# Constant matmuls ahead of and behind the modulation matmuls, and the load of the parameters, in a fused adaLN block with a routed expert FFN

## What was changed

Eleven constant matmuls stand ahead of the modulation products in place of seven, and one behind them in place of three: 20 in all in place of 18. The load of `par` moves from ScalarE's queue (third there) to SyncE's queue (second there, ahead of `wproj`).

```diff
             sp.dma_start(xs[:, first, :], xv[:, first, :]).then_inc(S("x_first"), 16)
+            sp.dma_start(par[:], par_d).then_inc(S("par_loaded"), 16)
             sp.dma_start(wproj[:], wproj_d).then_inc(S("wproj_loaded"), 16)
...
-            idle_work(7)
+            idle_work(11)
             pe.wait_ge(S("wmod_loaded"), 16)
             pe.wait_ge(S("csilu_ready"), 1)
...
             m.then_inc(S("mods_ready"), 1)
-            idle_work(3)
+            idle_work(1)
             pe.wait_ge(S("ident_ready"), 1)
...
             act.dma_start(wmod[:], wmod_d).then_inc(S("wmod_loaded"), 16)
-            act.dma_start(par[:], par_d).then_inc(S("par_loaded"), 16)
             act.preload_act_table_set("natural_log_exp_and_others")
```

## What the kernel has to compute

```python
mod = (_silu(c) @ wmod).reshape(16, 6, 1, -1)       # c: 16 x 128, wmod: 128 x 768
sa, ca, ga, sb, cb, gb = (mod[:, n] for n in range(6))
ga = (2 * (ga >= 0) - 1) * maximum(abs(ga), 0.25)   # gb alike
h = layernorm(x) * (1 + ca) + sa                    # x: 16 x 256 x 128, f32
x = x + ga * attn(h)     # k, v, r: projections of h mixed with its row before
                         # (time_mix), a running max and sum over time
                         # (time_decay, time_first), sigmoid(r) * wkv @ Wo
h = layernorm(x) * (1 + cb) + sb
x = x + gb * ffn(h)      # logits = h @ gate_w; the two best experts, each
                         # (silu(h @ w1) * (h @ w3)) @ w2 by its weight
```

## Baseline

| | |
|---|---|
| time, median of 3 runs | 366.4 us (365.38 to 367.13) |
| profiled execution: time, span | 367.52 us, 365.7 us |
| mean granted clock | 0.934 |
| PE busy | 311.7 us (85%) |
| DVE busy | 262.4 us (72%) |
| ACT busy | 185.2 us (51%) |
| chain that ended last: PE, DVE, ACT, issue | 62%, 18%, 8%, 6% |
| constant matmuls (L529), whole kernel | 18 |

### One profiled run, no edit

The page is one execution under the profiler, slowest core; times in us unless marked ns, Lnnn a source line. Parts: engine busy times, 40 slices in busy tenths (PEclk is TensorE's granted clock), DMA queues, the critical chain, the costliest instruction groups (busy, mean ns, idle before and its releaser), DMA issues.

```text
span 365.7 us, 7578 instructions
## 1 busy us (share of the span) xinstructions
PE 311.7 (85%) x1785; PEld 240.9 (66%) x1786; DVE 262.4 (72%) x767; ACT 185.2 (51%) x361; POOL 151.8 (42%) x186
## 2 busy tenths in 40 slices
PE   6966777696686937898999999999999999999970
PEld 3524335363343534776888888888888888888860
DVE  4588997978899997695766556665666656587671
ACT  4386798878886663435333333333333333555540
POOL 2050002057647767664667433333333333333340
PEclk9998998768988768999999999999999999999996
DMA  7699206071185114112223314311111111344942
GB/s 260 181 245 411 73 0 110 6 137 52 44 150 126 52 45 100 54 53 58 60 81 97 88 44 121 84 54 43 43 43 48 53 44 45 103 141 123 282 148 57
DMA packets 29913, 36.22 MB, mean 99 GB/s; under 512 B 4877, under 2 KB 21937, under 8 KB 29760
## 3 DMA queue, kind: packets, MB, share of 16 engines
q1 hardware_dynamic: 22416, 18.47, 19.2%
q0 software_dynamic: 6624, 16.86, 16.7%
q10 hardware_dynamic: 848, 0.60, 0.5%
HBM read 24.27 MB, written 12.09 MB: 99 GB/s over the span
## 4 chain that ended last, share of the span: by engine, by line
PE 62%; DVE 18%; ACT 8%; issue 6%; DMA 3%; POOL 1%; DVEq 0%; ACTq 0%; POOLq 0%; SPq 0%
PE bank L733 17%; PE bank L716 8%; PE bank L717 8%; PE bank L718 8%; PE bank L725 8%; PE bank L666 2%; DVE bn L1038 2%; DVE pmax L1113 2%; PE bank L641 1%; DVE arena L1130 1%; DMA wmod<-in_wmod 1%; ACT xn L829 1%; PE bank L529 1%; PE bank L623 1%; PE bank L647 1%
## 5 line engine op out<-in xcount | busy, mean ns | idle before, releaser
L487 POOL DMA_INDIRECT choice_rows<-arena,X x71 | 69.7, 981 | 112.7 <-ACT arena L982 98.2
L733 PE MATMUL bank<-w,arena 128*128 x568 | 75.6, 276 | 1.8 <-DVE xTl L1386 1.0
L982 ACT ACTIVATE arena<-bank,X 128x128 f32<-128x128 f32 x71 | 26.1, 367 | 94.1 <-PE bank L733 94.1
L733 PEld LDWEIGHTS bank<-w,arena 128*128 128x128 f32 x568 | 69.0, 192 | 3.1 <-issue 3.0
L1384 DVE CAST xTh<-bank 128x128 fp32r<-128x128 f32 x71 | 20.7, 291 | 64.7 <-PE bank L666 63.5
L716 PE MATMUL bank<-w13h,xTh 128*128 x142 | 62.2, 438 | 1.5 <-DVE xTl L1386 1.5
L718 PE MATMUL bank<-w13h,xTl 128*128 x142 | 56.0, 395 | 0.0
L717 PE MATMUL bank<-w,xTh 128*128 x142 | 56.0, 394 | 0.0
L972 ACT ACTIVATE arena<-bank 128x512 f32<-128x512 f32 x71 | 42.3, 598 | 23.4 <-PE bank L718 23.4
L1393 DVE TENSOR_TENSOR arena<-arena,bank 128x512 f32<-128x512 f32 x71 | 48.2, 679 | 2.9 <-ACT arena L972 2.5
L725 PE MATMUL bank<-ident,arena 128*128 128x128 f32 x284 | 42.8, 273 | 2.1 <-DVE arena L1399 1.9
(11 more groups left out here) (187 smaller groups left out, 476.2 us busy)
## 6 DMA issues: line engine op xcount, KB each, us to landing
X<-expert_rows SPq DMA_DIRECT2D x71, 65.0 KB, 1.9
w13h<-in_w POOLq DMA_DIRECT2D x8, 512.0 KB, 13.4
w<-in_w POOLq DMA_DIRECT2D x8, 512.0 KB, 7.5
hrow<-choice_rows SPq DMA_DIRECT2D x7, 512.0 KB, 4.9
w<-in_w SPq DMA_DIRECT2D x1, 2048.0 KB, 12.5
out<-xs SPq DMA_DIRECT2D x7, 256.0 KB, 4.8
choice_rows<-arena,X POOLq DMA_INDIRECT x71, 2.4
expert_rows<-padrow SPq DMA_DIRECT2D x16, 65.0 KB, 3.9
```

The costliest lines, as they stand in the source:

```text
L487: pool.indirect_dma_start(y_d, bass.IndirectOffsetOnAxis(ap=X[b][:, C:C + 1].bitcast(U32), axis=0), yy[b][:], None, bounds_check=2 * TOKEN ...
L733: m = pe.matmul(pY, hhT[b % 2][:, k * P:(k + 1) * P], w2[:, bass.ds(off + k * P, P)], start=k == 0, stop=k == FB - 1)
```

## A guess before measuring

The prediction took the first 14 us to be bound by waits through TensorE's order. From 366.4 us it took 0.5 us for 365.9 us, and small gains elsewhere gave 365.7 us, range 363.0 to 367.5 us.

## Measured

New time over old: 0.9896, so faster.

The changed kernel takes 362.95 us (median of 7 runs, 361.3 to 364.29) against 366.98 us (median of 7, 365.38 to 368.09): a ratio of 0.9896, 95% interval 0.9863 to 0.9929, or about 3.8 us. Timed a second time, on another occasion, it gave 0.9927 (0.9897 to 0.9958), about 2.7 us. Both intervals overlap; the gain is 2.7 to 3.8 us. Ratios and intervals leave out single executions more than 1.5% above the fastest of the same kernel, and they are not the quotients of the medians, which are 0.9890 and 0.9946 here (4.0 and 2.0 us); gains in us are worked out from the ratios.

What follows compares the result with a forecast made beforehand.

Steps and rivals of the forecast that it cites:

- The chain ran through TensorE's own order from the landing of wmod: First 14 us: wmod's load releases the modulation products at 6.01 us, then constant matmuls and transposes lead to the first projection.
- The four further constant matmuls fill the gap and overshoot it by 0.1 to 0.2 us: Ahead of the modulation: four more constant matmuls, 1.72 us, fill TensorE's 1.51 us idle time, overshooting unless wmod lands later.
- the likeliest case: Front of the kernel: first projection begins while TensorE is still slow, leaving some 0.5 of 0.7 us, for 365.9 us.
- The other branch of the forecast: Front of the kernel: unbroken work from 1.33 us makes TensorE fast before the transposes; another 2 to 3 us go.
- Two constant matmuls fewer behind save 0.86 us: Behind the modulation: the prediction counted 2 x 0.43 us, all of it on the chain.
- The earlier parameters count nothing: Before the transposes: VectorE's 0.70 us wait goes, but transposes wait for TensorE's order, not the normalized rows; nothing counted.
- VectorE's scans carry the shift to the experts: After the first projection: the earlier start, about 0.7 us, passes through VectorE's scans to the experts.
- An earlier front may fall into one more slow stretch (368.4 us): Later projections and expert tiles: each matmul takes twice its time in another slow stretch; the kernel ends 2 us later.

## Afterwards

### Why the prediction had the direction right and the likeliest size too small

Measured: 366.98 to 362.95 us (ratio 0.9896, 0.9863 to 0.9929), and 0.9927 (0.9897 to 0.9958) on a second occasion. Forecast: 365.7 us, 363.0 to 367.5 us, with 0.33 for faster by over 0.5%. The time came out faster by over 0.5%, to which the forecast gave 0.33; it gave 0.56 to a change within 0.5%. The first timing lies 0.05 us under the low end of the range, the second, 363.66 us, inside it.

The main cause: four more constant matmuls close the 1.5 us gap in TensorE's work ahead of the modulation, from the unbroken row TensorE reaches full speed around the modulation and keeps it, and the modulation products, the constant matmuls behind them and the transposes of the first chunk take half their time (the products 0.96 us in place of 1.89 us, a constant matmul 0.22 us in place of 0.43 us, a transpose 0.11 us in place of 0.21 us). With the rest of the change in place and only these four taken out, the kernel took 365.35 us, a ratio of 0.9963 (0.9927 to 0.9999), against 0.9896 and 0.9927 with them; with the four as the only change it took 364.1 and 364.5 us, 0.9961 both times (0.9928 to 0.9993, 0.9933 to 0.9989). The second part of the cause is the move of the load of the parameters to SyncE's queue, with which wmod lands earlier, as told below.

Four kernels with three constant matmuls behind the modulation set the two parts side by side. With neither the ratio is 1; with the fill alone it was 0.9961, twice; with the moved parameters alone 0.9976 (0.9942 to 1.001); with both 0.9911 (0.9878 to 0.9943). So the fill was worth some 1.4 us without the move and 2.4 us with it, the move some 0.9 us without the fill and 1.8 us with it. Each ratio is known to about 1.2 us either way, so the two parts are shown and their exact sizes are not.

Point by point:

- **The chain ran through TensorE's own order from the landing of wmod.** Right for the kernel before. In every trace the first modulation and the first scan move with TensorE's queue. With the full change the chain starts in the row of constant matmuls, and ScalarE's modulation of 1.03 us takes the place of the last five constant matmuls in it.
- **The four further constant matmuls fill the gap and overshoot it by 0.1 to 0.2 us.** Wrong in the overshoot. In the two traces of the changed kernel the products start at 5.96 and 6.00 us where they started at 6.01 us, though in the second all eleven took 4.88 us at half speed. The sum set 1.72 us against idle time counted from the end of the seventh. But one constant matmul begins 0.43 us after the other while each is recorded with some 0.63 us, so they overlap. Counted from the start of the first, eleven end the row at 1.33 + 11 x 0.43 = 6.06 us, with nothing to speak of left over. What the sum did not see is that wmod itself lands earlier: with seven ahead and the parameters moved, the products start at 5.20 us, so in the changed kernel the row outlasts the load by about 0.8 us.
- **TensorE speeds up at about the same moment as before (the likeliest case, -0.5 us).** This is the step that failed. The one trace of the kernel before, fast only at about 13.9 us, was taken for the rule. In the six traces of kernels with eleven constant matmuls in one row, two of them of the full change, TensorE was fast before or during the modulation products and stayed so through the transposes. In the five traces with seven ahead of the wait it went through all four transposes at half speed in three, and through the products and the first one or two of the transposes in two. The row without a break is what the six have in common, more than the closed gap: in one trace with the fill alone TensorE became fast within the row of eleven and stayed fast over a gap of 0.39 us. The first scan, the sum of it all, started at 12.23 to 12.98 us in the six traces with the fill and at 13.67 to 16.09 us in the five without. The other branch of the forecast, fast before the transposes, for 363.3 us, is what happened; 362.95 and 363.66 us were measured.
- **Two constant matmuls fewer behind save 0.86 us.** Mis-sized. At full speed three take 0.82 us and not 1.46 us, and with the three put back the kernel kept its gain: 363.19 us, 0.9911 (0.9878 to 0.9943). First scans at 12.72 us against 12.23 and 12.56 us put the term at 0.2 to 0.5 us.
- **The earlier parameters count nothing.** Wrong. They were taken for a matter of VectorE's wait of 0.70 us, which indeed is not on the chain while TensorE is slow. But with the move wmod also lands earlier. It takes 4.5 to 4.9 us from issue to landing in the traces with the parameters on ScalarE's queue, and 3.6 to 4.1 us where they are on SyncE's. With the fill the three timings with moved parameters were at 0.9896, 0.9927 and 0.9911, the three without at 0.9952, 0.9961 and 0.9961: some 1.7 us on average. With the gap open the move alone gave 0.9976 (0.9942 to 1.001). The profiled executions show 0.4 us of this at most in the first scan (12.23, 12.56 and 12.72 us with, 12.60, 12.66 and 12.98 us without). That the rest comes from executions in which wmod lands after the row has ended and the gap opens again is argued from one trace (a gap of 0.39 us with the fill alone) and not shown.
- **VectorE's scans carry the shift to the experts.** Right: 3.86 us at the first scan, 3.89 us at the first expert product, 3.9 us in the span.
- **An earlier front may fall into one more slow stretch (368.4 us).** The loss did not come. Slow stretches move about: 30.9 to 34.2 us before, between 54 and 58 us after. From the first scan to the first expert product it is 135.72 - 12.60 = 123.1 us in the shortest trace and 138.79 - 12.98 = 125.8 us in the longest, both of the same kernel (the fill alone), which is why one trace can't stand for the gain.

On the moment at which TensorE becomes fast, the Trainium skill, page "TensorE: Matmul & The Clock Gate", section "Part 1: The HAM clock gate", says that the throttled state is the default, that sustained activity releases it, and that the moment varies from run to run because the monitor runs free of the kernel's start. The traces agree that the slow level comes first (0.43 us for a constant matmul from 1.33 us on) and that the moment varies: two of the kernel before have the first scan at 16.09 and 14.14 us. The reason that it gives for this is not shown here, and work without idle time was not enough by itself: in the first trace of the kernel before TensorE was busy from 6.01 us until past 13 us and at half speed all that time. The gain of a closed gap should then differ from execution to execution, by whether the same kernel would have been fast early or late without it. The times hint at it: with seven ahead and the parameters moved, two of ten executions took 362.2 to 362.5 us and most of the others 365 us or more, and so with three constant matmuls behind as with one. None of these short ones was traced.

What stays open: the exact split between the fill and the earlier wmod, and a kernel with the full change but with four of the eleven constant matmuls moved behind the wait for wmod. It took 364.5 us, 0.9959 (0.9926 to 0.9992), though its gap was open and its first scan came at 15.69 us. It falls short of the full change, but why it gains at all is not explained by its start. In its one trace 348.4 us lie behind the start of the first scan, against 349.6 us in both traces of the kernel before and 348.2 to 350.7 us in all eleven. Differences behind the scan are thus as large as the gains of the single parts, and an early first scan alone does not stand for a short time.

### What to carry to other kernels

Where a kernel begins with filler on TensorE, look in the timeline whether it lasts until the first real operand lands; an idle gap of 0.7 to 1.5 us between filler and real work came with TensorE at half speed for much of the next 4 to 8 us here, and closing it was worth more than the filler cost (some 1.4 us by itself). Size the filler for the latest landing and bring that landing forward too: it is one budget, and moving a small load to another queue changed it by 0.8 us. Judge such a change by many executions, since the moment at which TensorE becomes fast is not the same in two traces of one kernel.

### What the runs showed of the hardware that was not expected

- The load of wmod, unchanged in size, queue and place, landed some 0.8 us sooner (3.6 to 4.1 us from issue in place of 4.5 to 4.9 us) when the load of the projection weights was issued 0.55 us later from the other queue, at 1.85 us and not at 1.30 us, and the small load of the parameters no longer stood behind it in its own queue. Issues of before and after, with KB and us from issue to landing:

```profile
wmod<-in_wmod ACTq DMA_DIRECT2D x1, 384.0 KB, 4.7
```

```profile
wmod<-in_wmod ACTq DMA_DIRECT2D x1, 384.0 KB, 3.6
```

By the busy time by stretch the DMA engines were full from 3 to 4 us on in both kernels (share 1.12 before, 1.11 after). That the loads share the engines is the plain reading; which of the two changes did it was not tried apart.
- In the first stretch the granted clock reads 1.00 while constant matmuls take 0.43 us each, half their full speed, in all the traces, and it stays at 1.00 when they speed up: until the first change that the column shows, durations tell the speed here and the column does not. In the second trace of the kernel before, whose column changes between 7 and 8 us, the same 0.42 us of a transpose stands beside 0.50.
- TensorE can become fast during a gap and fall back after it: in that trace it was fast at 5.97 us, straight after 1.47 us of idling, and at a granted clock of 0.50 from 8 to 11 us while it was busy without a break.
